# Feed-forward passes of a two-layer decoder in tiles of 128 tokens instead of 100-token rows

## The diff under test

Both feed-forward passes take the 3200 tokens as 25 tiles of 128, four tiles to a group: six groups of 512 tokens and a last one of 128. The memory pass writes its finished rows to DRAM (after_memory), the experts read them in tiles and write tiles to after_experts, and the second attention loads x_tokens from there, 28 rows in one transfer and the last 4 in another. The first tiles of the experts are loaded during the memory pass. qffn's loop over groups is unrolled. The opening waits of the attention passes are split: biases and norm settings are awaited first, and the weight matrices only where they are used (in the PE and GpSimd streams). The mask of row 0 in the memory pass is made on GpSimd in place of ScalarE. In the last group of experts and qffn every operation takes only the one tile.

```diff
+        self.source, self.x_rows, self.rows_in = source, self.sbuf("x_rows0", [128, GROUP, DIM]), self.sem("rows_in0")
...
+        sp.dma_start(self.x_rows[:, :, :], self.source.rearrange("b s d -> (b s) d")[0:GROUP * 128]
+                     .rearrange("(t p) d -> p t d", p=128)).then_inc(self.rows_in, 16)
...
         for p in range(2):
             sp.dma_start(self.x_rows[p][:, :, :],
-                         self.source[GROUP * p:GROUP * (p + 1)].rearrange("b s d -> s b d")).then_inc(self.rows_in[p], 16)
+                         self.source.rearrange("b s d -> (b s) d")[GROUP * 128 * p:GROUP * 128 * (p + 1)]
+                         .rearrange("(t p) d -> p t d", p=128)).then_inc(self.rows_in[p], 16)
...
+        def rows_arrived(engine, begin, end):
+
+            for (row, _), arrived in zip(weights.row_loads, weights.rows_in):
+                if begin <= row < end:
+                    engine.wait_ge(arrived, 16)
...
-                pool.wait_ge(weights_in, WEIGHTS)
-                if first:
-                    pool.wait_ge(x_in[0], 16)
...
+                pool.wait_ge(weights_in, WEIGHTS)
+                rows_arrived(pool, 0, BODY)
...
-                act.wait_ge(weights_in, WEIGHTS)
+                act.wait_ge(settings_in, GIVEN)
...
-def experts_pass(nc, x_tokens, ident, minus_half, wg, wu, wd, opening, following):
-
-
-    GROUPS = BATCH // GROUP
-    TOK = GROUP * SEQ
+def experts_pass(nc, source, target, ident, minus_half, wg, wu, wd, opening, following):
+
+
+
+    TOKENS = BATCH * SEQ
+    TOK = GROUP * 128
+    GROUPS = -(-TOKENS // TOK)
+    LEFT = TOKENS // 128 - (GROUPS - 1) * GROUP
...
+        def tiles(g):
+            return LEFT if number(g) and g == LAST_GROUP else GROUP
+
+        def tokens(g):
+            return tiles(g) * 128
+
         def group_range(engine, step):
 
-            step(0, 0)
-            with engine.Fori(0, (GROUPS - 2) // 2) as j:
-                step(2 * j + 1, 1)
-                step(2 * j + 2, 0)
-            step(LAST_GROUP, LAST_GROUP % 2)
+
+            step(0, 0, 0)
+            with engine.Fori(0, (GROUPS - 3) // 2) as j:
+                step(2 * j + 1, 1, j)
+                step(2 * j + 2, 0, j + 1)
+            for g in range(LAST_GROUP - 1, GROUPS):
+                step(g, g % 2, g // 2)
+
+        def tiled(rows, g):
+
+            return rows.rearrange("b s d -> (b s) d")[bass.ds(g * TOK, tokens(g))].rearrange("(t p) d -> p t d", p=128)
 
         with nc.Block() as block:
 
             @block.sync
             def _(sp):
+                def load_rows(g, p):
+                    if not number(g) or g >= 2:
+                        sp.wait_ge(added, EXPERTS * (g - 2) + 1)
+                    sp.dma_start(x_rows[p][:, 0:tiles(g), :], tiled(source, g)).then_inc(rows_in[p], 16)
+
+                def store(g, p):
+                    sp.wait_ge(x_new, g + 1)
+                    sp.dma_start(tiled(target, g), total[p][:, 0:tiles(g), :]).then_inc(stored[p], 16)
+
+                def step(g, p, half):
+                    if not number(g) or 1 <= g < LAST_GROUP:
+                        load_rows(g + 1, 1 - p)
+                    if not number(g) or g >= 1:
+                        store(g - 1, 1 - p)
+
                 for e in range(1, EXPERTS):
                     sp.dma_start(wg_sb[e][:, :, :], wg[e].rearrange("(k p) f -> p k f", p=128)).then_inc(expert_in[e], 16)
                     sp.dma_start(wu_sb[e][:, :, :], wu[e].rearrange("(k p) f -> p k f", p=128)).then_inc(expert_in[e], 16)
                     sp.dma_start(wd_sb[e][:, :, :], wd[e].rearrange("(k p) d -> p k d", p=128)).then_inc(expert_in[e], 16)
+                    if e == 2:
+                        load_rows(1, 1)
                 following.load(sp)
+                group_range(sp, step)
+                sp.wait_ge(stored[0], 16 * ((GROUPS + 1) // 2 - 1))
+                sp.wait_ge(stored[1], 16 * (GROUPS // 2))
+                following.load_rows(sp, 0)
+                store(LAST_GROUP, LAST_GROUP % 2)
+                sp.wait_ge(stored[LAST_GROUP % 2], 16 * ((GROUPS + 1) // 2))
+                following.load_rows(sp, 1)
...
                 def gate_up(g, u, p):
                     e, f = u // FT, u % FT
+                    if number(g) and g == 0 and u == 0:
+                        pe.wait_ge(xt_ready, 1)
                     if number(g) and g == 0 and f == 0:
                         pe.wait_ge(expert_in[e], EXPERT)
                     if not number(g) or g >= 1 or u >= 2:
                         pe.wait_ge(hidden_ready, UNITS * g + u - 1)
                     for w, ps in ((wg_sb, gate_ps), (wu_sb, up_ps)):
                         for k in range(KD):
-                            last = nc.tensor.matmul(ps[:, u % 2, 0:TOK], w[e][:, k, f * 128:(f + 1) * 128], x_t[p][:, k, :],
+                            last = nc.tensor.matmul(ps[:, u % 2, 0:tokens(g)], w[e][:, k, f * 128:(f + 1) * 128],
+                                                    x_t[p][:, k, 0:tokens(g)],
                                                     start=(k == 0), stop=(k == KD - 1))
                     last.then_inc(gate_up_done, 1)
 
...
 
                     pe.wait_ge(hidden_ready, UNITS * g + FT * (e + 1))
                     after(pe, added, EXPERTS * g + e)
-                    for r in range(GROUP):
+                    for r in range(tiles(g)):
                         for k in range(FT):
-                            last = nc.tensor.matmul(out_ps[0:SEQ, r // 2, (r % 2) * DIM:(r % 2 + 1) * DIM],
-                                                    hidden_t[:, (FT * e + k) % (2 * FT), r * SEQ:(r + 1) * SEQ],
+                            last = nc.tensor.matmul(out_ps[:, r // 2, (r % 2) * DIM:(r % 2 + 1) * DIM],
+                                                    hidden_t[:, (FT * e + k) % (2 * FT), r * 128:(r + 1) * 128],
                                                     wd_sb[e][:, k, :], start=(k == 0), stop=(k == FT - 1))
                     last.then_inc(down_done, 1)
...
-                def gather_rows(g):
-
-                    after(dve, xt_done, g)
-                    nc.vector.tensor_copy(x_rows[:, :, :], x_tokens[:, bass.ds(g * GROUP, GROUP), :]).then_inc(rows_ready, 1)
...
+                    if e == 0:
+                        dve.wait_ge(rows_in[p], 16 * (half + 1))
+                        after(dve, stored[p], 16 * half)
+                    for r in range(tiles(g)):
+                        base = total[p][:, r, :] if e else x_rows[p][:, r, :]
                         last = nc.vector.scalar_tensor_tensor(
-                            out=total[p][:, r, :], in0=out_ps[0:SEQ, r // 2, (r % 2) * DIM:(r % 2 + 1) * DIM],
+                            out=total[p][:, r, :], in0=out_ps[:, r // 2, (r % 2) * DIM:(r % 2 + 1) * DIM],
                             scalar=mix[p][:, r, e:e + 1], in1=base, op0=ALU.mult, op1=ALU.add)
...
                 def scale_rows(g, p):
                     dve.wait_ge(rstd_ready, g + 1)
-                    for r in range(GROUP):
-                        last = nc.vector.tensor_scalar(x_tokens[:, g * GROUP + r, :], total[p][:, r, :], mean_var[:, r, 0:1],
+                    for r in range(tiles(g)):
+                        last = nc.vector.tensor_scalar(total[p][:, r, :], total[p][:, r, :], mean_var[:, r, 0:1],
                                                        rstd[:, r:r + 1], ALU.subtract, ALU.mult)
                     last.then_inc(x_new, 1)
...
-    GROUPS = BATCH // GROUP
-    TOK = GROUP * SEQ
+    TOK = GROUP * 128
+    TILES_IN_ALL = BATCH * SEQ // 128
+    GROUPS = -(-TILES_IN_ALL // GROUP)
...
-        def group_range(engine, step):
-
-
-            for g in range(2):
-                step(g, g, 0)
-            with engine.Fori(1, GROUPS // 2 - 1) as j:
-                for p in range(2):
-                    step(2 * j + p, p, j)
-            for g in range(LAST_GROUP - 1, GROUPS):
+        def tiles(g):
+            return min(GROUP, TILES_IN_ALL - GROUP * g)
+
+        def tokens(g):
+            return 128 * tiles(g)
+
+        def half_tiles(g, h):
+            return min(HALF, tiles(g) - HALF * h)
+
+        def group_range(step):
+            for g in range(GROUPS):
                 step(g, g % 2, g // 2)
...
+                def store_rows(n):
+
+                    sp.wait_ge(x_new, AHEAD * (n + 1))
+                    sp.dma_start(x_after[bass.ds(AHEAD * n, AHEAD)].rearrange("b s d -> s b d"),
+                                 x_tokens[:, bass.ds(AHEAD * n, AHEAD), :]).then_inc(x_stored, 16)
...
                         load(AHEAD * (j + 1) + p, p)
+                        if p == 2:
+                            store_rows(j - 1)
...
+                        sp.wait_ge(x_stored, 16 * (BATCH // AHEAD - 2))
                         following.load(sp)
+                    if p == 2:
+                        store_rows(BATCH // AHEAD - 2)
...
+                store_rows(BATCH // AHEAD - 1)
```

(92 more changed lines are left out.)

382 lines of the change are left out of this document (190 added, 192 removed).

## What the kernel has to compute

```python
x = _layernorm(x + _L0_attn_ref(x, ...), axis=-1)                      # 16 heads, causal, own pre-norm
x = _layernorm(x + _L0_xattn_ref(x, ctx_2048, mask_BxS2_bk0), axis=-1) # one head of 256, masked
x = _layernorm(x + _L0_ffn_ref(x, ...), axis=-1)                       # 8 experts, 256 -> 256 -> 256, all computed
x = _layernorm(x + _L1_attn_ref(x, ...), axis=-1)                      # 16 heads, causal
x = _layernorm(x + _L1_xattn_ref(x, ctx_2048, ctx_2048), axis=-1)      # 16 heads over the context
x = _layernorm(x + _L1_ffn_ref(x, ...), axis=-1)                       # int8 weights, 256 -> 1024 -> 256

# experts: the weight of each of the 8 experts comes from each token's own router value
inh = jax.nn.sigmoid(x @ Wr / temperature)
# quantized feed-forward
gate = jax.nn.silu(_qmatmul(x, w_gate, s_gate)); up = _qmatmul(x, w_up, s_up)
return _qmatmul(gate * up, w_down, s_down)
```

## The kernel as it stood

| | us |
|---|---|
| Median of 3 runs | 3353.92 (3353.47 to 3360.26) |
| The profiled execution, its time | 3360.44 |
| Its span | 3358.7 |
| PE busy | 3099.8 (92%) |
| DVE busy | 2339.7 (70%) |
| ACT busy | 1718.5 (51%) |
| GpSimd (POOL) busy | 1403.3 (42%) |

### Its profile

The page is one execution under the profiler, slowest core; times in us unless marked ns, Lnnn a source line. Parts: engine busy times, 40 slices in busy tenths (PEclk is TensorE's granted clock), DMA queues, the critical chain, the costliest instruction groups (busy, mean ns, idle before and its releaser), DMA issues. The chain is left out here.

```text
span 3358.7 us, 103779 instructions
## 1 busy us (share of the span) xinstructions
PE 3099.8 (92%) x36960; PEld 2186.8 (65%) x36960; DVE 2339.7 (70%) x4111; ACT 1718.5 (51%) x3362; POOL 1403.3 (42%) x2182
## 2 busy tenths in 40 slices
PE   6999799899889999998899799999999999997998
PEld 5776455555556666665677567777777777775676
DVE  4666588888865555554455478888888888886565
ACT  3555555555621111111455457777777777776443
POOL 3444476776740000000343434445444454543664
PEclk9999799999989999999999889999999999999999
DMA  5000277777760000000300047877777777774011
GB/s 126 1 0 1 74 199 195 191 196 195 193 199 2 1 1 0 0 0 20 75 0 0 2 110 172 181 175 176 181 173 177 181 172 178 179 171 115 26 42 30
DMA packets 194035, 345.06 MB, mean 103 GB/s; under 512 B 36030, under 2 KB 149330, under 8 KB 186230
## 3 DMA queue, kind: packets, MB, share of 16 engines
q1 hardware_dynamic: 192614, 342.34, 42.4%
q10 hardware_dynamic: 1296, 1.12, 0.1%
HBM read 258.14 MB, written 78.51 MB: 100 GB/s over the span
## 5 line engine op out<-in xcount | busy, mean ns | idle before, releaser
L2677 DVE TENSOR_REDUCE cross_part_max<-cross_max_ps 100x2 f32<-100x960 f32 (+1 forms) x768 | 867.8, 1158 | 157.0 <-PE cross_max_ps L2580 95.3
L2490 ACT ACTIVATE cross_probs<-cross_prob_ps 124x400 f32<-124x400 f32 x1536 | 735.2, 503 | 254.1 <-PE cross_prob_ps L2595 226.5
L2595 PE MATMUL cross_prob_ps<-cross_query_op,cross_key_op 99*128 99x100 bf16 x6144 | 546.8, 209 | 6.8 <-ACT cross_probs L2490 1.6
L2595 PEld LDWEIGHTS cross_prob_ps<-cross_query_op,cross_key_op 99*128 99x128 bf16 x6144 | 377.6, 98 | 220.6 <-ACT cross_probs L2490 98.3
L2576 PE MATMUL cross_max_ps<-cross_key_op,cross_query_op 96*100 96x480 bf16 (+1 forms) x1536 | 464.9, 375 | 2.2 <-DVE cross_part_max L2677 2.1
L2611 PE MATMUL cross_out_ps<-cross_probs,cross_values 120*32 120x100 f32 x12288 | 344.9, 253 | 15.5 <-ACT cross_out_t L2497 14.7
L1008 ACT ACTIVATE moe_tanh_g<-moe_gate_ps 128x400 f32<-128x400 f32 x128 | 64.5, 504 | 505.4 <-PE moe_up_ps L1058 505.4
L2611 PEld LDWEIGHTS cross_out_ps<-cross_probs,cross_values 120*32 120x32 f32 x12288 | 260.7, 110 | 48.3 <-issue 18.5
L763 DVE TENSOR_REDUCE attn_row_max<-attn_score_ps 100x8 f32<-100x800 f32 x128 | 127.1, 993 | 199.9 <-PE attn_score_ps L603 199.9
L995 POOL TENSOR_TENSOR moe_rstd<-moe_var_eps,shared_minus_half 100x4 f32<-100x4 f32 x8 | 8.1, 1009 | 590.3 <-DVE moe_var_eps L1206 590.3
L1827 POOL TENSOR_TENSOR memory_parts<-memory_rest,memory_zeros 128x1464 bf16<-128x1464 f32 x63 | 166.5, 2643 | 199.4 <-DVE memory_rest L2061 199.4
(11 more groups left out here) (257 smaller groups left out, 6302.1 us busy)
## 6 DMA issues: line engine op xcount, KB each, us to landing
cross_key_op<-key_parts SPq DMA_DIRECT2D x384, 183.0 KB
key_parts<-memory_parts SPq DMA_DIRECT2D x567, 122.0 KB
cross_key_op<-key_parts SPq DMA_DIRECT2D x384, 122.0 KB
memory_keys<-in_ctx SPq DMA_DIRECT2D x32, 1320.0 KB
cross_keys<-in_ctx SPq DMA_DIRECT2D x32, 1320.0 KB
cross_key_op<-key_parts SPq DMA_DIRECT2D x384, 61.0 KB
memory_keys<-in_ctx SPq DMA_DIRECT2D x32, 124.0 KB
cross_keys<-in_ctx SPq DMA_DIRECT2D x32, 124.0 KB
```

Of the source, the lines that this page charges most:

```text
L2490: nc.scalar.activation(probs[:, (CHUNKS * g + c) % 2, i, :], prob_ps[0:LAST, i % 2, 0:FOUR_Q], ACT.Exp, scale=SCALE).then_inc(probs_ready, 1)
L2595: last = nc.tensor.matmul(target, key_op[g][:, c, i, n * TILE:n * TILE + FULL], query_op[:, FOUR * g + i, :], start=(t < TILES - 1), stop= ...
L2677: nc.vector.tensor_reduce(part_max[:, h:h + 2, c], max_ps[0:SEQ, 2 * pair:2 * pair + 2, 0:chunk_width(c)], AX.X, ALU.max).then_inc(max_tak ...
```

## A guess before measuring

The experts pass was taken as bound by TensorE, qffn as close to it. Terms -49 + 12 - 20 + 6 - 3 - 3 + 5 - 3 + 3 = -52 us gave 3302 us, range 3280 to 3328 us.

## On the chip

Faster: a run takes 2.2% less time than it did.

The changed kernel takes 3281.14 us (3279.28 to 3282.93) against 3354.46 us before: ratio 0.9778, 95% interval 0.9761 to 0.9795, so 73 us less where 52 were forecast. The profiled execution took 3281.82 us, its span 3280.1 us.

The account below looks back on a forecast made before the run.

Parts of the forecast that it names:

- fewer down matmuls: Experts: 224 fewer down instructions at 0.22 us, about 49 us less; quantized feed-forward: 168 of 768 go, 20 us less.
- The short last group of the experts: Experts' last 128 tokens: weight loads of 0.191 us against matmuls of about 0.12 us, some 9 us back, plus about 3 us.
- The other 3 us of the term: Experts' last group: about 3 us back for its shorter units, in which the chain PE, ScalarE, DVE shows.
- The quantized feed-forward, put at 14 us of gain: qffn, close to bound by TensorE: 20 us less from fewer down instructions, some 6 us given back.
- The 6 us given back: qffn: its short last group and a larger first group cost some 6 us.
- The start, put at 3 us of gain: First pass starts norm and transposes under the weight transfers: about 3 us of 3.4 us before the first weight matmul.
- The memory pass, put at no change: Memory pass: perhaps 3 us gained by the first mask off ScalarE, perhaps 3 us lost to stores.
- The mask's 3 us: Memory pass: taking the first mask off ScalarE gives perhaps 3 us.
- the 3 us for the new stores: Memory pass: its stores of rows to DRAM cost perhaps 3 us.
- the way to a slower kernel that the forecast thought strongest: Memory pass slows by a tenth, second attention waits for 2.9 MB: 60 us and more back, 3365 us; slower, chance 0.03.
- The edge behind the experts, put at 2 us of cost: Experts to next pass: one tile instead of four saves some 3 us; store, reload and barrier add about 5 us.
- The 6.9 us: Before the change: end of the experts' chain, from the last moments to the next pass's first transpose, took 6.9 us.

## Afterwards

### Why the gain was larger than forecast

The main cause of the outcome is the one that the forecast named: fewer down matmuls, whose price here, 0.228 us an instruction with 128 tokens held and 0.227 with 100, follows the 256 columns that move and not the tokens held. In the experts 224 of 1024 such instructions went, and their busy time fell from 231.9 to 182.6 us; with the experts alone back at 100-token tiles the kernel gave back 48 us of the 73. In the quantized feed-forward 168 of 768 went, 91.5 to 71.7 us; with that pass alone as it was, 21 us came back. The forecast had 49 and 20 us for these two. What it missed lies in the terms around them, nearly all in one direction: by the traces, whose spans differ by 78.6 us, about 12 us in the experts, 7.5 in the quantized feed-forward, 4 in the memory pass and 2 at the start. By the medians (73 us) the whole miss is 21 us; the rest is that the profiled execution of the kernel before was 6 us slower than its median.

**The short last group of the experts, put at 12 us of cost: wrong, it cost about nothing.** The forecast set a matmul of 128 columns, some 0.12 us, against the 0.191 us record of a weight load, as if the longer one set the pace. The records of successive loads overlap in the trace: four of them, with their matmuls, take 0.445 us, so 0.111 us each. With gate and up of that group computed three times over, 256 instructions added 26.8 us to the pass, 28.4 by this price less 1.4 us of idle time filled; at 0.191 us it would have been 49. The other 3 us of the term were for the chain over ScalarE and VectorE. The experts of that group follow each other every 2.65 us, which is 16 x 0.111 + 4 x 0.22, and PE waited for the chain only at the group's second expert, 1.4 us, and at its end, 0.7 us. The experts' stretch fell by 46.8 us where 35 were summed, and the difference is these 12 us. The profile before had the sign of it in the experts' router products, where only 8 columns move and each instruction has its own load:

```profile
1033.70 1.50 PE L1088 MATMUL moe_xt_ps<-moe_wr,moe_x_t 128*100 128x8 f32 x16
1035.05 2.17 PE L1068 MATMUL moe_out_ps<-moe_wd,moe_hidden_t 128*100 128x256 f32 x9
```

Sixteen of them start in 1.35 us, 0.084 us each, though a load's record is 0.167 us long. In the changed kernel, with 128 tokens held, it is 0.106 us against a record of 0.190:

```profile
1031.39 1.85 PE L1143 MATMUL moe_xt_ps<-moe_wr,moe_x_t 128*128 128x8 f32 x16
1033.09 3.27 PE L1123 MATMUL moe_out_ps<-moe_wd,moe_hidden_t 128*128 128x256 f32 x14
```

So the f32 load has a pace of its own, which follows the columns held, and at 128 it just fits under the 0.111 us of a 128-column matmul. The Trainium skill, "TensorE: Matmul & The Clock Gate", section "LDWEIGHTS (loading the stationary operand)", prices a load by its columns, at columns/1.2 ns; that is an estimate of 107 ns for 128 columns and 83 ns for 100. The trace agrees for these f32 loads, at 0.106 and 0.084 us. For the bf16 loads of the quantized feed-forward the measurement is lower: in its short group six gate instructions of 128 columns, each with a load of 128, start in 0.33 us, 0.055 us each.

**The quantized feed-forward, put at 14 us of gain: undersized, it was 21.5 us.** Its 20 us from the down matmuls were right. The 6 us given back by a short last group and a larger first group did not come on balance: idle time of PE in that stretch fell from 30.9 to 28.7 us. Both costs were there. The first gate matmul comes 8.8 us after the first transpose instead of 7.3, and in the short group PE waits once for VectorE and then works at the lower clock:

```profile
3254.45 0.51 PE L1545 MATMUL qffn_gate_ps<-qffn_x_parts,qffn_gate_w 128*128 128x128 bf16 x6 [2.75 <-DVE qffn_hidden L1606]
...
3255.13 4.45 PE L1568 MATMUL qffn_out_ps<-qffn_down_w,qffn_hidden_parts 128*128 128x256 bf16 x24
```

These 24 take 4.29 us to the start of the next group, where 24 take 2.62 us at full clock; the granted clock from 3257 to 3259 us is 0.50 of full, 1.2 GHz. But the end is shorter by more. The last products wait for the parts of the hidden values that GpSimd makes, in the kernel before of 400 columns:

```profile
3330.81 2.78 PE L1512 MATMUL qffn_out_ps<-qffn_down_w,qffn_hidden_parts 128*100 128x256 bf16 x24
3337.25 13.56 PE L1512 MATMUL qffn_out_ps<-qffn_down_w,qffn_hidden_parts 128*100 128x256 bf16 x96 [3.65 <-POOL qffn_hidden_parts L1390]
```

and in the changed kernel of 128:

```profile
3267.34 2.78 PE L1568 MATMUL qffn_out_ps<-qffn_down_w,qffn_hidden_parts 128*128 128x256 bf16 x24
3270.55 2.79 PE L1568 MATMUL qffn_out_ps<-qffn_down_w,qffn_hidden_parts 128*128 128x256 bf16 x24 [0.43 <-POOL qffn_hidden_parts L1447]
```

The wait went from 3.65 to 0.43 us. Before, the clock granted after it was 0.50 (1.2 GHz) up to 3343 us, so that the 96 products took 13.56 us where four times 2.62 would be 10.5; after the wait of 0.43 us it stays at 1.00 and the 24 take 2.79 us. So the short group made the end cheaper by about 6 us (3.2 of wait, 3 of clock), about what its own wait and clock and the larger first group cost, and nothing of the 6 us remained.

**The start, put at 3 us of gain: undersized, 5.1 us.** The forecast took the distance between the first transpose and the first weight matmul for what could be hidden. The whole chain moved instead: first transpose from 15.96 to 10.88 us, first weight matmul from 19.34 to 14.26 us, still released by ScalarE and not by a transfer.

```profile
10.88 0.93 PE L581 MATMUL attn_pair_ps<-shared_ident,attn_normed 100*128 100x100 f32 x4 [10.88 <-DVE attn_normed L767]
14.26 1.67 PE L591 MATMUL attn_pair_ps<-attn_x_t,attn_wq 128*128 128x200 f32 x4 [2.45 <-ACT attn_x_t L493]
```

Before, the power that the norm needs (the reciprocal root of the variance, on GpSimd) stood behind the wait for all weights and biases, and now it does not:

```profile
12.89 0.56 POOL L405 TENSOR_TENSOR attn_rstd<-attn_var_eps,shared_minus_half 100x1 f32<-100x1 f32 x1 [6.88 <-DMA attn_bias_o<-in_L_attn_bo]
```

```profile
7.80 0.57 POOL L415 TENSOR_TENSOR attn_rstd<-attn_var_eps,shared_minus_half 100x1 f32<-100x1 f32 x1 [1.77 <-DVE attn_var_eps L758]
```

That is the 5.1 us: the old wait held back work that needed only the row and the norm's settings.

**The memory pass, put at no change: it gained 3.9 us.** The mask's 3 us were about right, and the 3 us for the new stores did not come. Before, the first mask stood in ScalarE's order ahead of the key copies, and PE waited 3.77 us for them:

```profile
352.99 5.97 ACT L1863 ACTIVATE memory_mask_bias<-memory_mask_row,memory_hidden_bias 1x1320 bf16<-1x1320 uint8 x1 [6.14 <-POOL memory_keys_t L1810]
...
359.53 3.71 PE L1955 MATMUL memory_turn_ps<-shared_ident,memory_keys 120*128 120x120 f32 x16 [3.77 <-ACT memory_keys_t L1877]
```

After, GpSimd makes it beside the copies, in the same 5.9 us, and PE runs its 24 transposes without a gap:

```profile
348.29 5.93 POOL L1921 TENSOR_SCALAR memory_mask_bias<-memory_mask_row 1x1320 bf16<-1x1320 uint8 x1
...
348.84 5.47 PE L2066 MATMUL memory_turn_ps<-shared_ident,memory_keys 120*128 120x120 f32 x24
```

From the first transpose to the first scores it was 10.5 us and is 6.6 us. With the mask back on ScalarE and the old waits restored, the distance was 10.5 us again and the start 5.7 us later. The whole pass took 628.9 to 632.4 us in the six traces with the mask on GpSimd and 633.9 and 634.3 us in the two with it on ScalarE. The rest of the memory pass kept its length (623.8 us both times) although it moves 3.3 MB more, at a DMA share of 0.73 instead of 0.71. So the way to a slower kernel that the forecast thought strongest, this pass slowed by a tenth under its stores, did not come about.

**The edge behind the experts, put at 2 us of cost: it costs 4.1 us, for a reason that was only half seen.** From the last down matmul to the next pass's first transpose it was 8.7 us and is 12.8 us, although the last norm now has one tile. The forecast had two parts here, 3 us less for a chain over one tile and 5 us more for store, reload and barrier. The first came out: from the start of the last down matmul to the end of the norm it was 6.7 us and is 3.3 us. (The 6.9 us that the forecast gave for the chain and the handover together are 6.6 us by its rows; no term hangs on it.) The second was 7.4 us: from the end of the norm to the first transpose it was 2.1 us and is 9.5 us. The store of that tile was issued 15.8 us after the reload of 28 rows and took 7.0 us to complete, and the barrier stands behind it. With 20 of these rows loaded earlier the same store took 1.7 us and the edge 7.4 us, against 13.0 us in the changed kernel run beside it. The 2 us that the first group gained at the front of the pass (the first gate matmul comes 3.1 us after the first transpose instead of 5.2, as the router's matmuls follow it) set off part of this. The Trainium skill, "DMA: Bandwidth & Descriptors", section "Queues, rings and completion order", says that each transfer engine takes the descriptors of one issuer's ring in order. The trace agrees as far as it goes: when the store was issued the transfer engines were still 73% busy, at 190 GB/s, they fell quiet (5% busy) only from 1529 us, and the store completed at 1530.3 us. Order in a ring and mere sharing of the engines are not told apart by these runs.

### What to carry to other kernels

Where weights and activations change sides between two products, count instructions by the operand that is held: with 256 columns moving, filling its 128 columns cost nothing per instruction and removed a share of them (here 22%), and putting the 100-token tiles back brought back 48 and 21 of the 73 us. Where hardly anything moves it is not free: with 8 columns moving an f32 instruction went from 0.084 to 0.106 us. Read the pace of a short matmul from the starts of successive instructions in a row of the timeline, not from the length of the load's record. By that price the ragged last group was free in the experts; in the quantized feed-forward it cost a wait of 2.75 us and some time at the lower clock, and gave about as much back at the end. And when a transfer that ends a pass is small, look at what was issued before it on the same queue: here 5.6 us could be had by moving a large load ahead.

### What was not expected of the hardware

- An f32 weight load of 128 columns has a record of 0.190 us, yet 128-column matmuls, each with its load, start every 0.111 us, and 256 more of them added 26.8 us. With 8 columns moving they start every 0.106 us at 128 columns held and every 0.084 us at 100.
- A store of 0.13 MB took 7.0 and 7.2 us behind a load of 2.9 MB issued 15.8 us earlier, and 1.7 us where the load had been issued 37 us earlier or was of 0.8 MB.
- After TensorE had waited 3.65 us the granted clock was 0.50 (1.2 GHz) for about 6 us of work, and 96 bf16 products took 13.56 us instead of about 10.5; after a wait of 0.43 us it stayed at 1.00 (2.4 GHz).
- GpSimd and ScalarE need the same time for a mask of 1320 elements on one partition, 5.93 and 5.97 us.
